# Second attention: order of scores, maximum products and weighted sum on TensorE

**Profiler page.** One profiled execution on the slowest core, in us unless ns is written; L12 is line 12 of the kernel. 1 busy time (PEld: TensorE's weight loads), 2 busy tenths in 40 slices (PEclk: granted clock), 3 DMA queues, 4 the chain that ended last, 5 costly groups with the idle time before them and its releaser, 6 DMA issues. The chain is left out here.

```text
span 4412.7 us, 79481 instructions
## 1 busy us (share of the span) xinstructions
PE 4006.8 (91%) x22864; PEld 2203.6 (50%) x22864; DVE 3042.7 (69%) x4235; ACT 2340.8 (53%) x4299; POOL 1314.4 (30%) x1781
## 2 busy tenths in 40 slices
PE   7587999999999999799975898999999999999988
PEld 3275555555555555488762343444444444434436
DVE  7655877777777778466656767677767776766741
ACT  6632555555555555334331656656656665656662
POOL 1100666656665666433320111111111111111110
PEclk9787999999999999899986979888879998978988
DMA  4367111211131111255545202222223322212307
GB/s 138 103 234 232 47 40 41 68 48 40 41 74 41 41 42 40 68 183 200 197 142 77 44 13 40 40 44 44 45 44 45 45 44 33 39 26 41 44 6 232
DMA packets 289846, 331.65 MB, mean 75 GB/s; under 512 B 133626, under 2 KB 227962, under 8 KB 275066
## 3 DMA queue, kind: packets, MB, share of 16 engines
q1 hardware_dynamic: 289402, 326.21, 30.3%
HBM read 182.89 MB, written 134.22 MB: 72 GB/s over the span
## 5 line engine op out<-in xcount | busy, mean ns | idle before, releaser
L1559 DVE TENSOR_REDUCE attend_part<-attend_item_ps 128x2 f32<-128x1024 f32 (+3 forms) x1280 | 1332.3, 1064 | 533.3 <-PE attend_item_ps L1433 342.5
L1508 ACT ACTIVATE attend_probs<-attend_score_ps 128x512 f32<-128x512 f32 (+3 forms) x2560 | 1173.3, 540 | 820.1 <-PE attend_score_ps L1461 815.4
L1461 PE MATMUL attend_score_ps<-attend_qs,attend_ks 49*128 49x512 f32 (+3 forms) x2560 | 901.0, 491 | 138.1 <-ACT attend_probs L1508 92.3
L784 ACT ACTIVATE attend_probs<-attend_score_ps,attend_scale_u 128x512 f32<-128x512 f32 x1024 | 701.2, 688 | 538.5 <-PE attend_score_ps L742 498.2
L825 DVE TENSOR_REDUCE attend_part<-attend_chunk_ps 128x1 f32<-128x512 f32 x1024 | 674.4, 683 | 296.2 <-PE attend_chunk_ps L709 295.9
L1461 PEld LDWEIGHTS attend_score_ps<-attend_qs,attend_ks 49*128 49x128 f32 x2560 | 397.9, 206 | 944.7 <-ACT attend_probs L1508 705.5
L807 POOL TENSOR_TENSOR attend_sum_p<-attend_sum_p,attend_probs 128x512 f32<-128x512 f32 x576 | 761.8, 1323 | 313.0 <-ACT attend_probs L784 273.3
L1539 POOL TENSOR_SCALAR_AFFINE_SELECT attend_probs<-attend_probs 128x128 f32<-128x128 f32 x1024 | 290.4, 294 | 1743.7 <-ACT attend_probs L1508 1723.0
L1433 PE MATMUL attend_item_ps<-attend_ks,attend_qs 48*128 48x512 f32 (+3 forms) x2560 | 680.8, 439 | 67.9 <-DMA attend_v<-v 54.5
L1474 PE MATMUL attend_pv_ps<-attend_probs,attend_v 128*32 128x512 f32 (+3 forms) x5120 | 691.5, 617 | 0.0
L717 PE MATMUL attend_pv_ps<-attend_probs,attend_v 128*64 128x512 f32 x2048 | 495.9, 605 | 0.0
(11 more groups left out here) (201 smaller groups left out, 4006.4 us busy)
## 6 DMA issues: line engine op xcount, KB each, us to landing
attend_qs<-parts SPq DMA_DIRECT2D x96, 256.0 KB, 8.7
attend_ks<-parts SPq DMA_DIRECT2D x96, 256.0 KB, 19.3
qk_hi<-project_hi SPq DMA_DIRECT2D x32, 512.0 KB, 4.2
qk_lo<-project_lo SPq DMA_DIRECT2D x32, 512.0 KB, 5.6
o<-attend_out SPq DMA_DIRECT2D x128, 128.0 KB, 2.0
parts<-between_hi SPq DMA_DIRECT2D x32, 512.0 KB, 3.1
parts<-between_lo SPq DMA_DIRECT2D x32, 512.0 KB, 4.3
v<-between_vs SPq DMA_DIRECT2D x64, 256.0 KB, 3.0
```

The costliest lines, as they stand in the source:

```text
L784: e.activation(probs[:, x % RING], score_ps[:, x % BANKS], ACT.Exp, scale=scale_u[:, s.side:s.side + 1]).then_inc(exp_done, 1)
L1461: e.matmul(score_ps[:, x % BANKS, off:], ks[rows, s.slot, h // W, kt * P:(kt + 1) * P], qs[rows, s.slot, h // W, q * BLOCK + off:(q + 1) * ...
L1508: e.activation(probs[:, x % RING, off:], score_ps[:, x % BANKS, off:], ACT.Exp, scale=DH1 ** -0.5).then_inc(exp_done, 1)
L1559: last = e.tensor_reduce(part[:, u_ * W:(u_ + 1) * W, j, kc], bank[:, :, 0:width], AX.X, ALU.max)
```

**Timings so far.**

| what | value |
|---|---|
| median of 3 runs | 4444.56 us (4437.32 to 4465.01) |
| profiled execution, its own time | 4414.45 us |
| its span | 4412.7 us |
| its mean granted TensorE clock | 0.907 |
| PE busy / DVE busy / ACT busy, whole span | 91% / 69% / 53% |
| stretch 3000 to 3200 us (second attention): PE, DVE, ACT busy | 187.60, 144.42, 124.60 us of 200 |
| granted clock in that stretch | 0.85 |
| granted clock, 3100 to 3110 and 3160 to 3170 us | 1.00 and 0.50 |
| a group at half clock: first scores at 3022.76 and next at 3027.25 us | 4.49 us |
| 2400 to 4200 us: TensorE's scores waiting for the exponential | 79.4 us, 320 times |
| 2400 to 4200 us: TensorE's scores waiting for the DMA of the row of maxima | 19.0 us, 7 times, longest 3.6 |

**Reference program.**

```python
def _L1_attn_ref(x, W_q, b_q, W_k, b_k, W_v, b_v, W_o, b_o):
    B, S, d = x.shape                      # 4, 2048, 256
    H, Dh = (NUM_HEADS, D_HEAD)            # 16, 16
    Q = x @ W_q + b_q
    ...
    scores = jnp.einsum('bhid,bhjd->bhij', Qh, Kh) / jnp.sqrt(jnp.asarray(Dh, dtype=x.dtype))
    causal = jnp.tril(jnp.ones((S, S), dtype=x.dtype))
    scores = scores * causal - NEG_BIG * (1.0 - causal)
    attn = jax.nn.softmax(scores, axis=-1)
    vals = jnp.einsum('bhij,bhjd->bhid', attn, Vh)
    ...
```

**Change tried.** In each group TensorE now issues the scores of heads 0, 1 and 2, then both pairs, then the score of head 3, then the weighted sum. Inside a pair the half w = 1 is computed before w = 0, so that the halves still alternate after the third score.

```diff
@@ -1428,7 +1428,7 @@
                     width = BLOCK if kc < q else (j + 1) * P
                     tile = q * BLOCK + j * P
-                    for w in range(W):
+                    for w in (1, 0):
                         rows = slice(w * HALF, w * HALF + R)
                         mm = e.matmul(bank[:, w, 0:width], qs[rows, s.slot, u_, tile:tile + P],
                                       ks[rows, s.slot, u_, kc * BLOCK:kc * BLOCK + width], start=True, stop=(kc < q))
@@ -1479,12 +1479,14 @@
                 cur = at(0)
                 for g in range(NG):
                     work = {n % 2: (s, t, n, rides) for s, t, n, rides in pairs_at(at, g)}
+                    for h in range(G1 - 1):
+                        if cur is not None:
+                            score(cur, g, h)
                     for half in range(2):
-                        if cur is not None:
-                            for w in range(W):
-                                score(cur, g, half * W + w)
                         if half in work:
                             pair(*work[half])
+                    if cur is not None:
+                        score(cur, g, G1 - 1)
                     if g == 0 and at(-1) is not None:
                         pv(at(-1), NG - 1)
                     if g > 0 and cur is not None:
```

**Effect.** The edit saved 4.5% of the run time.

| kernel | median us | lowest to highest | runs |
|---|---|---|---|
| before | 4449.5 | 4437.32 to 4465.01 | 4 |
| changed | 4249.65 | 4240.4 to 4260.92 | 4 |

The changed kernel takes 0.955 of the time of before (95% interval 0.9508 to 0.9592), about 200 us less. The profiled execution of the changed kernel took 4256.29 us; its span is 4254.6 us at a mean granted clock of 0.923. The profiled execution of before was quicker than all four timed ones (4414.45 us, span 4412.7 us, clock 0.907), so the two traces differ by 158 us only.

The account below looks back on a forecast made before the run. TensorE sets the pace, its fourth score waiting for the first exponential, with a VectorE floor beside it. Savings of 119, 59 and some 20 us make about 200 us; less a third, 4310 us was predicted, range 4225 to 4425.

Parts of the forecast that it names:

- The path and its direction: Second attention, TensorE: first exponential fixes the fourth score's start, about 1.18 us; pairs go ahead of it; faster by over 1%: 0.80.
- The size at full clock: Full-width groups, second attention: 2.84 us falls to 2.5 us, 0.34 us less each; 119 us over 500 x 0.7 groups.
- The forecast's floor by VectorE: Full-width group at full clock: two mean maxima of about 1.23 us each on VectorE, 2.46 us, limit the group.
- The size at half clock: Full-width groups: behind both pairs the fourth score no longer waits; about 0.6 us less each, 59 us over 140 x 0.7.
- The third taken off the sum: Whole saving cut by a third: longer waits for the negated maxima's row by DMA, second pair holding up the fourth score.
- The sum of the terms: Second attention's saving before the cut: 119 us full clock, 59 us half clock, some 20 us narrow groups; about 200 us.
- Slower, by more half-clock stretches: Row's DMA stalls, then half clock, in every unit; VectorE's bank waits delay exponentials: 4500 us; slower by over 1%: 0.07.
- The order of halves: Pairs in second attention: the two row halves still alternate, so the pairs keep overlapping; no size given.

**Why the prediction was right, and where it was off.**

**Main cause.** The gain comes from moving the second pair out of the stretch between the fourth score and the weighted sum into TensorE's wait for the first exponential. In a group with full-width scores at full clock the fourth score doesn't start earlier than about 1.18 us after the first score, in either kernel: 0.05 us after the first exponential's end. In the kernel before, 0.66 us then passed to the weighted sum, most of them for the second pair; now it is 0.43 us. The mean interval from one such weighted sum to the next went from 2.84 to 2.60 us. With the third score moved up but only one pair ahead of the fourth score, the kernel took 4442.48 us against 4439.03 us of before, and the group stayed at 2.84 us. With both pairs ahead of the fourth score and the third score behind them, it took 4234.99 us. That shows which move matters: the second pair's. The same order also came with a higher granted clock, an estimated quarter of the gain (43 of 163 us between the two traces), whose own cause is open.

**The path and its direction: right.** The forecast said that the start of the fourth score is fixed by the first exponential, that work placed ahead of it is free, and that the time ends lower, 4310 us with a range of 4225 to 4425 us; measured were 4249.65 us, against 4449.5 us of before.

**The size at full clock: too large.** The forecast took 0.34 us off each full-width group, counting 0.2 to 0.25 us from the fourth score to the weighted sum. Measured were 0.43 us in a typical group (0.41 us on average), and 0.24 us saved. A score that stands alone ahead of the weighted sum costs nearly as much as its whole duration (0.50 us), while a pair product starts 0.10 us after a score. A smaller part of the miss is that the pairs don't always fit in the wait: in 53 of 378 such groups the fourth score started late behind them, and its mean start went from 1.22 to 1.29 us. The forecast's floor by VectorE, 2.46 us for two maxima, was not reached. The Trainium skill, in "TensorEngine Tiling (Array Packing)", section Key Properties, says that changing the tiling mode drains the engine. The trace agrees as far as it goes: scores and pairs use half of the array's rows (49*128 and 48*128 in the profile's lines), the weighted sum all rows and a quarter of the columns for each head (128*32), and it starts 0.43 us after the score at full clock, 0.72 us at half clock. The exponentials don't hold it: it reads those of the group before, which in the group measured had ended 1.88 us earlier. No run here took the mode change away.

**The size at half clock: too large, by a step that held in part.** The forecast was that behind both pairs the fourth score no longer waits for the exponential, and 0.6 us go in each of 98 full-width groups. In groups whose pairs have no products of the causal mask it still waits: it starts at 1.48 us, 0.05 us after the first exponential's end, the pairs having taken only 0.89 us of TensorE before it, and 0.43 us go (4.49 to 4.06 us). In 12 of the 22 full-width half-clock groups with pair work it did not wait, as forecast, but there the mask products had made the pairs longer, and it started only at 1.93 to 2.21 us. The groups were fewer too: 65 such intervals in the kernel before.

**The third taken off the sum: little of it came.** The sum of the terms was about 200 us, and a third was taken off for longer waits at the DMA of the row of maxima and for the second pair holding up the fourth score. At the timed median 200 us is what came. The waits of the scores for the row hardly grew; from the list of waits, 2400 to 4160 us of the changed kernel (us in total, times, longest):

```profile
PE attend_score_ps L1461 <- issue: 23.0, 7, 3.6
PE attend_item_ps L1433 <- DVE attend_part L1561: 21.1, 59, 0.6
PE attend_score_ps L1461 <- DMA attend_qs<-attend_row: 16.4, 6, 4.4
...
PE attend_score_ps L1461 <- ACT attend_probs L1510: 7.8, 22, 0.5
```

The waits named for the row took 16.4 us against 19.0 us before; with those of the same instructions for which the profile names no releaser ("issue": 23.0 against 16.9 us) it is 39.4 against 35.9 us. The wait of the pairs for an item bank is there (21.1 us, at most 0.6 us in any one), and the fourth score was held up behind the pairs, as feared, in 53 full-width groups at full clock and 12 at half clock; at 0.07 us on average over 378 full-clock groups that is an estimated 26 us, and the 2.60 us already hold it. TensorE's idleness put down to the exponential went from 79.4 us in 320 cases to 7.8 us in 22, since the pairs fill it; the fourth score's weight load still shows the wait, hidden behind pair work.

**A term that was missing.** Each kind of group saved less than forecast, about 120 us together between the two profiled executions. The higher granted clock (0.87 to 0.90 in the stage) went with about 43 us more, an estimate from the counts of groups at either clock, which the forecast did not have. So the total fell close to the raw sum partly by luck, as two errors cancel: per-group savings too large, and no clock term. The forecast of 4310 us then stood 60 us above the result by the third taken off. The remaining 40 us or so between the two profiled executions (158 us apart) and the medians (200 us apart) are spread between executions: in the larger set of runs of the kernel before that the experiments were compared with, the clock was 0.895 to 0.91, and the profiled one had 0.907.

**Slower, by more half-clock stretches: did not come.** The forecast named one way to a slower kernel: longer stalls at the row's DMA, each followed by a stretch at half clock. The stalls do cost clock, in the changed kernel too. One such stall, from windows of the changed kernel (busy us of PE, PEld, DVE, ACT and POOL, then granted clock, DMA share, GB/s):

```profile
3070.00:3080.00 10.00, 6.41 (x60) 2.96 (x56) 6.94 (x7) 3.77 (x12) 3.69 (x13) 1.00 0.99 190
3080.00:3090.00 10.00, 8.65 (x42) 4.79 (x43) 4.45 (x4) 5.33 (x10) 0.00 (x0) 0.54 0.04 9
3090.00:3100.00 10.00, 9.93 (x60) 4.22 (x58) 7.56 (x7) 6.68 (x14) 0.00 (x0) 0.78 0.01 2
```

```profile
3081.35 1.21 PE L1461 MATMUL attend_score_ps<-attend_qs,attend_ks 49*128 49x512 f32 x3 [4.43 <-DMA attend_qs<-attend_row]
```

TensorE idled 4.43 us for the row, and came back at half clock. The Trainium skill, in "TensorE: Matmul & The Clock Gate", Part 1, gives the two levels as 1.2 and 2.4 GHz. The trace agrees that there are two: a weighted sum takes 1.93 us at the lower and 1.07 us at the higher. But stalls did not become more frequent (12 intervals of over 5.5 us in either trace), and the half-clock stretch after one became shorter: 10 to 65 us, 30 on average, in the kernel before, 7 to 31 us, 14 on average, in the changed one (after each idleness of TensorE of over 1.5 us in the stage, 12 and 13 of them). With one pair ahead of the fourth score, which brought no gain, the average was 19 us. Why the clock comes back sooner in the new order is not settled: no run changed the clock by itself.

**The order of halves: indifferent.** The forecast counted on alternating halves for the overlap of the pairs. Without the swap the new order took 4257.98 us (ratio 0.9599, interval 0.953 to 0.9668) against 0.955 with it, and in the old order the swap changed nothing (0.9991). In the old order the second pair stands behind the fourth score, where no wait hides it, and the weighted sum still started 0.66 us after the score with either order of halves.

**What to carry to other kernels.**

When an engine's instruction waits for another engine at a fixed time after an earlier one, everything that is independent and now stands behind it should go ahead of it, as long as it fits in the wait; moving only work that was already ahead brings nothing. Look also for the places where it doesn't fit: here the pairs with mask products outlasted the wait in a part of the groups. Measure the start of the waiting instruction from the event that fixes it, not the idle time shown in front of it: here 0.21 us of TensorE's idleness were shown, but 0.24 us per group were won, as the wait also covered time in which TensorE was finishing the products ahead, and the stretch behind the waiting score went from 0.66 to 0.43 us. Price the last instruction ahead of a different kind of product by the measured distance to it, not by its share in a dense sequence.

**What the runs showed that was not expected.**

- A single score ahead of the weighted sum costs 0.43 us of start-to-start distance at full clock and 0.72 us at half clock, against 0.10 us from a score to the pair product behind it.
- The exponential fixes the fourth score at half clock too (1.48 us), where the pairs have no mask products: it takes 0.60 us at either clock, but TensorE's slower work delays its start, to 0.83 us after the first score instead of 0.54 us.
- The order of work alone moved the mean granted clock of the whole execution, on one chip: it was 0.895 to 0.913 in the kernels with one pair ahead of the fourth score, 0.922 to 0.932 in those with both.
- TensorE's busy share is 93% of the stage before (1781.65 of 1920 us) and 96% after (1683.39 of 1760 us), with 98 us less busy time for the same instructions. Part of that is the higher clock, and how large a part was not measured; but a busy share of 93% did not mean that only 7% could be won.
